# A routed expert layer behind two token layers on one core: only the last tile of each expert's row list is blanked, the result ring and the closing buffers are deeper, and two streams are woven in another order

## The edit

The fill of `x_rows` goes out. An expert's region grows by 128 rows, and once all batches are counted SyncE writes one tile of empty rows behind the last row of each expert's list (17 DMAs of 144 KB). Result tiles `ys` have eight slots, not four; they share their memory with the staging buffer of the weights. In the end four buffers of y (in the space of both weight tensors) and four of x take turns instead of two, and the first four loads of x are issued before the wait for the last result rows. The four strings of the weave are others.

```diff
 ORDER = dict(
-    tensor="araarrrrarrrararrararrarararrararrararr...
+    tensor="aaarrarrrrrrararrarrraararraararrarrara...
     ...                                # the other three likewise, same counts of letters
-            G.memset(empty_row[:, 0:D + NE], 0.0)
-            G.memset(empty_row[:, D + NE:ROW], 1.0).then_inc(rows_made, 1)
     ...
-            sc.wait_ge(rows_made, 1)
-            for e in range(NE):
-                sc.dma_start(x_rows[e * B * S:(e + 1) * B * S].rearrange("(r p) c -> p r c", p=P),
-                             empty_row[:].unsqueeze(1).broadcast_to([P, B * S // P, ROW])).then_inc(rows_empty, 16)
-            sc.dma_start(x_rows[N_ROWS:N_ROWS + P], empty_row[:]).then_inc(rows_empty, 16)
             sc.wait_ge(const_ready, 1)
     ...
-N_ROWS = NE * B * S
+REGION = B * S + P
+N_ROWS = NE * REGION
-Y_RING = 4
+Y_RING = 8
-        w_raw = sb("w_raw", [P, 2, WE])
+        w_in_ys = sb("w_in_ys", [P, Y_RING * D])
+        w_raw = w_in_ys[:, 0:2 * WE].rearrange("p (a c) -> p a c", c=WE)
-        ys = sb("m_ys", [P, Y_RING, D])
+        ys = w_in_ys[:].rearrange("p (a d) -> p a d", d=D)
-        y4 = [y_all[:, 4096 * i:4096 * i + 4096].rearrange(...) for i in range(2)]
+        y4 = [w[:].bitcast(F32)[:, i:i + NT * TOPK * D].rearrange(...)
+              for w in (w_lo, w_hi) for i in (0, NT * TOPK * D)]
+        x_end = [x_tok[0][:], x_tok[1][:]] + [...]      # halves of xs and of xr[1]
+        RING = 4
     # SyncE, before the tiles
+            sp.wait_ge(list_ready, 1)
+            end = table_row(mybir.EngineType.SP, 3, slice(0, NE), N_ROWS - P)
+            for e in range(NE):
+                sp.dma_start(x_rows[bass.ds(end[e], P)], xs[:, GROUP - 1, :]).then_inc(rows_empty, 16)
+            sp.dma_start(x_rows[N_ROWS:N_ROWS + P], xs[:, GROUP - 1, :]).then_inc(rows_empty, 16)
             for par in range(2):
                 sp.wait_ge(rows_out[par], 16 * NT * TOPK * B // 2)
-            sp.wait_ge(list_ready, 1)
+            sp.wait_ge(rows_empty, 16 * (NE + 1))
     # SyncE, the end
+            sp.wait_ge(sem["h_f"], at(B, "h_f", 0) + TILES)
+            for b in range(RING):
+                load_x(b)
             for u in range(Y_RING):
                 sp.wait_ge(ys_out[u], 16 * TILES // Y_RING)
-            for b in range(2):
+            for b in range(RING):
                 load_y(b)
             for b in range(B):
                 sp.wait_ge(sem["x_final"], b + 1)
-                sp.dma_start(rows(out[b:b + 1]), x_tok[b % 2][:]).then_inc(sem["x_out"], 16)
-                if b + 2 < B:
+                sp.dma_start(rows(out[b:b + 1]), x_end[b % RING]).then_inc(sem["x_out"], 16)
+                if b + RING < B:
                     sp.wait_ge(sem["x_out"], 16 * (b + 1))
-                    load_y(b + 2)
+                    load_x(b + RING)
+                    load_y(b + RING)
     # VectorE: where each list ends
+            V.scalar_tensor_tensor(table[0:1, 3, 0:NE], bank[7][0:1, 128:128 + NE], -1.0, first_row[0:1, 0, :], ALU.add, ALU.add)
```

More of the change, by code:

```diff
@@ L60 @@
 ORDER = dict(
[L61 to L64, removed]
+    tensor="aaarrarrrrrrararrarrraararraararrarrarararrraararararrraarrarararrraararaaraaarrrrrraarrrrraaaaarraaaaraaraaaaa",
+    vector="ararrrarrarrraararrrrraarraarararrarararraarrarararrarraarrararraarraraarrarararaarrrrarraararraaaaraaraaaaaraa",
+    scalar="aarrrrrraarrarrraraaarrraraararrrrarrrrrararrraarraaraaraaarrrraaarraaaaaraarararrarrarrrarrrraaaarraaaaaaarraa",
+    gpsimd="arrrrrarrarrrarrrrrraraarrarararrrarrrarraararrarraaraaaaraaaraarrraaararraraaaaaarraaraaaarraarrrrarraraararaa",
 )
@@ L94, in program @@
     y_rows = nc.dram_tensor("y_rows", (B * S * TOPK + 1, D), F32, kind="Internal").ap()
-    mid_token_layers(nc, t, x3, x_rows)
+    mid_token_layers(nc, t, x3)
     expert_layer(nc, t, x3, x_rows, y_rows, out)
@@ L118, in end, with mid_token_layers @@
         assert self.n == self.per, f"{self.n} links in a batch, not {self.per}"
-def mid_token_layers(nc, t, x3, x_rows):
+def mid_token_layers(nc, t, x3):
     with ExitStack() as ctx:
@@ L135, in mid_token_layers @@
         act_own = ctx.enter_context(nc.semaphore("act_own"))
-        rows_made = ctx.enter_context(nc.semaphore("rows_made"))
-        rows_empty = ctx.enter_context(nc.semaphore("rows_empty"))
         ident = sb("ident", [P, P])
@@ L175, in mid_token_layers @@
         tick = sb("tick", [P, 1])[:]
-        empty_row = sb("empty_row", [P, ROW])
         x_new = sb("x_new", [P, NT, D])
@@ L825, in _ @@
             batches_woven(sc, ORDER["scalar"], attention_ffn, rwkv_head, rwkv_tail)
-            sc.wait_ge(rows_empty, 16 * (NE + 1))
         @block.tensor
@@ L1207, in expert_layer @@
         const_ready = ctx.enter_context(nc.semaphore("m_const_ready"))
+        rows_empty = ctx.enter_context(nc.semaphore("m_rows_empty"))
         own_done = ctx.enter_context(nc.semaphore("m_own_done"))
@@ L1254, in expert_layer @@
         position = sb("m_position", [P, 2])
-        table = sb("m_table", [1, 3, 160], I32)
+        table = sb("m_table", [1, 4, 160], I32)
         x_tok = [sb(f"m_x_tok{i}", [P, NT, D]) for i in range(2)]
@@ L1269, in expert_layer @@
         s_g, s_h, s_hh, s_hl = (h[:, 0:2 * P].rearrange("p (a c) -> p a c", c=P) for h in (sg, hf, hh, hl))
-        ys = sb("m_ys", [P, Y_RING, D])
+        ys = w_in_ys[:].rearrange("p (a d) -> p a d", d=D)
         y_idx = sb("m_y_idx", [P, Y_RING], U32)
-        y_all = w_lo[:].bitcast(F32)
-        y4 = [y_all[:, 4096 * i:4096 * i + 4096].rearrange("p (i k d) -> p i k d", i=NT, k=TOPK) for i in range(2)]
+        y4 = [w[:].bitcast(F32)[:, i:i + NT * TOPK * D].rearrange("p (i k d) -> p i k d", i=NT, k=TOPK)
+              for w in (w_lo, w_hi) for i in (0, NT * TOPK * D)]
+        x_end = [x_tok[0][:], x_tok[1][:]] + [x[:, 0:NT * D].rearrange("p (a d) -> p a d", d=D) for x in (
+            xs[:, GROUP // 2:, :].rearrange("p a c -> p (a c)"), xr[1][:].rearrange("p a c -> p (a c)"))]
         yn = xr[0][:, :, 0:D]
@@ L1282, in bc, with all_in @@
             return ap.broadcast_to(shape)
+        def all_in(b):
+            return 32 * N_GROUPS + (32 if b % RING == 0 else 0) + 32 * (b // RING + 1)
+        RING = 4
         N_LOAD = 6
@@ L1323, in _, with load_x, load_y @@
                 sp.dma_start(xs[:, u, :], x_rows[N_ROWS:N_ROWS + P]).then_inc(xs_in[u // 2], 16)
+            def load_x(b):
+                sp.dma_start(x_end[b % RING], rows(x3[b:b + 1])).then_inc(xs_in[b % RING], 16)
+            def load_y(b):
+                sp.dma_start(y4[b % RING].rearrange("p i k d -> p i (k d)"),
+                             y_rows[b * S * TOPK + 1:(b + 1) * S * TOPK + 1].rearrange("(i p k) d -> p i (k d)", p=P, k=TOPK)).then_inc(xs_in[b % RING], 16)
+            sp.wait_ge(sem["h_f"], at(B, "h_f", 0) + TILES)
+            for b in range(RING):
+                load_x(b)
             for u in range(Y_RING):
                 sp.wait_ge(ys_out[u], 16 * TILES // Y_RING)
[L1328 to L1331, removed]
-            for b in range(2):
+            for b in range(RING):
                 load_y(b)
@@ L1350, in _ @@
             V.memset(before[:], 0.0)
+            V.memset(xs[:, GROUP - 1, 0:D + NE], 0.0)
+            V.memset(xs[:, GROUP - 1, D + NE:ROW], 1.0)
             V.memset(tiles[:, 2, :], 1.0)
@@ L1465, in _ @@
                 own.link(V.tensor_tensor(lists[:, c, 3:4], position[:, c:c + 1], lists[:, c, 3:4], ALU.subtract))
-                own.link(V.scalar_tensor_tensor(lists[:, c, 1:2], lists[:, c, 0:1], float(B * S // P), lists[:, c, 3:4], ALU.mult, ALU.add))
+                own.link(V.scalar_tensor_tensor(lists[:, c, 1:2], lists[:, c, 0:1], float(REGION // P), lists[:, c, 3:4], ALU.mult, ALU.add))
                 V.tensor_scalar(lists[:, c, 1:2], lists[:, c, 1:2], float(N_ROWS // P), None, ALU.min)
@@ L1531, in end @@
                 own.link(ins)
-                ve.wait_ge(x_in[b % 2], 8 * B + 32 * (b // 2 + 1))
-                V.tensor_tensor(x_tok[b % 2][:], x_tok[b % 2][:], yn, ALU.add).then_inc(sem["x_final"], 1)
+                ve.wait_ge(xs_in[b % RING], all_in(b))
+                V.tensor_tensor(x_end[b % RING], x_end[b % RING], yn, ALU.add).then_inc(sem["x_final"], 1)
             for b in range(B):
@@ L1544, in _ @@
             G.iota(y_row[:], [[TOPK * P, NT], [0, NE]], base=0, channel_multiplier=TOPK, allow_small_or_imprecise_dtypes=True)
-            G.iota(first_row[:], [[0, NT], [B * S, NE]], base=1, channel_multiplier=0, allow_small_or_imprecise_dtypes=True)
+            G.iota(first_row[:], [[0, NT], [REGION, NE]], base=1, channel_multiplier=0, allow_small_or_imprecise_dtypes=True)
             G.iota(steps[:], [[0, NE], [P, 32]], base=0, channel_multiplier=0, allow_small_or_imprecise_dtypes=True).then_inc(const_ready, 1)
@@ L1798, in _ @@
             for b in range(B):
-                pe.wait_ge(x_in[b % 2], 8 * B + 32 * (b // 2 + 1))
+                pe.wait_ge(xs_in[b % RING], all_in(b))
```

(2 more changed lines are left out.)

## The computation

```python
x = x + ln(attention(ln(x)))      # 16 heads, window of 128, plus a pooled remote part and a gate
x = x + ln(ffn(ln(x)))            # ternary weights, 1024 hidden
x = x + ln(rwkv(ln(x)))           # a scan over the tokens, 16 heads of 16
x = x + ln(moe(ln(x)))

def moe(x):                       # x: 4096 tokens x 256
    scores = sigmoid(x @ gate_w.T)                      # 16 experts
    _, idx = top_k(scores + gate_b, 4)
    w = take_along_axis(scores, idx); w = w / sum(w) * 2.5
    y = sum over the 4 experts e of a token: w_e * (silu(x @ w1_e) * (x @ w3_e)) @ w2_e
    return y + shared_expert(x)
```

## Where the time went without the edit

| | before |
|---|---|
| median of 3 runs | 2776.1 us |
| the profiled execution's own time | 2776.92 us |
| span of the profiled execution | 2775.1 us |
| PE, DVE, ACT, POOL busy | 1927.4, 1572.6, 847.5, 792.1 us |
| HBM read, written | 65.06 MB, 121.78 MB |

### One profiled run, no edit

One profiled execution on the slowest core, in us unless ns is written; L12 is line 12 of the kernel. 1 busy time (PEld: TensorE's weight loads), 2 busy tenths in 40 slices (PEclk: granted clock), 3 DMA queues, 4 the chain that ended last, 5 costly groups with the idle time before them and its releaser, 6 DMA issues. The chain is left out here.

```text
span 2775.1 us, 34488 instructions
## 1 busy us (share of the span) xinstructions
PE 1927.4 (69%) x10658; PEld 1206.9 (43%) x10659; DVE 1572.6 (57%) x3248; ACT 847.5 (31%) x1771; POOL 792.1 (29%) x627
## 2 busy tenths in 40 slices
PE   0003879978988988989979979976534446677665
PEld 0001545544544544544544544542134436666532
DVE  0201245966966966966966966966645534444433
ACT  0001334433433433433533523521023313333300
POOL 0000000431431431431431431432437733333310
PEclk9655679999999999999998998986566668878988
DMA  9996000000000000000000000000034423333345
GB/s 330 328 324 221 1 8 1 1 9 9 1 8 9 1 8 9 1 11 6 1 16 1 1 16 1 1 8 0 0 104 155 143 97 99 103 98 96 99 167 197
DMA packets 140821, 186.75 MB, mean 67 GB/s; under 512 B 12089, under 2 KB 127485, under 8 KB 140544
## 3 DMA queue, kind: packets, MB, share of 16 engines
q10 hardware_dynamic: 69104, 78.79, 8.9%
q1 hardware_dynamic: 58512, 70.32, 8.1%
q0 software_dynamic: 13056, 35.68, 3.3%
HBM read 65.06 MB, written 121.78 MB: 67 GB/s over the span
## 5 line engine op out<-in xcount | busy, mean ns | idle before, releaser
L562 DVE TENSOR_TENSOR_SCAN s_buf<-r_work,kvb 128x512 f32<-128x512 f32 x256 | 362.2, 1415 | 0.0
L662 POOL TENSOR_TENSOR p_buf<-s_buf,r_work 128x512 f32<-128x512 f32 x128 | 151.7, 1185 | 486.9 <-DVE s_buf L562 486.9
L662 POOL TENSOR_TENSOR r_work<-s_buf,r_work 128x512 f32<-128x512 f32 x128 | 165.0, 1289 | 228.7 <-DVE s_buf L562 228.7
L1567 POOL DMA_INDIRECT y_rows<-m_ys,m_y_idx x144 | 141.0, 979 | 262.3 <-ACT m_ys L1643 164.7
L722 ACT ACTIVATE probs<-bank_s,nmx 128x256 f32<-128x256 f32 (+1 forms) x512 | 187.0, 451 | 93.6 <-DVE nmx L425 90.0
L740 ACT ACTIVATE pt<-bank_s 128x1024 f32<-128x1024 f32 (+1 forms) x128 | 117.5, 918 | 250.0 <-PE bank_s L1001 250.0
L551 DVE TENSOR_TENSOR kvb<-r_work,bank 128x512 f32<-128x512 f32 x256 | 174.5, 682 | 24.4 <-PE bank L1119 14.0
L856 PE MATMUL bank_s<-xT,wqkv 128*128 128x512 f32 x128 | 63.6, 645 | 168.0 <-ACT xT L691 168.0
L425 DVE TENSOR_REDUCE nmx<-bank_s 128x4 f32<-128x1024 f32 (+1 forms) x128 | 138.2, 1080 | 63.4 <-PE bank_s L951 62.7
L627 POOL TENSOR_TENSOR rstd<-vare,mhalf 128x4 f32<-128x4 f32 x48 | 48.3, 1007 | 432.5 <-DVE vare L358 432.5
L1118 PE MATMUL bank<-v_hi,sel_v 128*128 128x512 f32 x256 | 137.7, 538 | 22.7 <-DVE kvb L551 14.8
(11 more groups left out here) (322 smaller groups left out, 4350.1 us busy)
## 6 DMA issues: line engine op xcount, KB each, us to landing
x_rows<-empty_row ACTq DMA_DIRECT2D x16, 4608.0 KB, 35.1
m_xs<-x_rows SPq DMA_DIRECT2D x146, 144.0 KB
w_lo<-y_rows SPq DMA_DIRECT2D x8, 2048.0 KB
m_x_tok<-x_after_rwkv SPq DMA_DIRECT2D x10, 512.0 KB
w_raw<-in_w SPq DMA_DIRECT2D x17, 256.0 KB
x_new<-in_x SPq DMA_DIRECT2D x8, 512.0 KB, 3.5
x_after_rwkv<-x_b SPq DMA_DIRECT2D x8, 512.0 KB, 3.7
out<-m_x_tok SPq DMA_DIRECT2D x8, 512.0 KB, 2.8
```

Of the source, the lines that this page charges most:

```text
L562: V.tensor_tensor_scan(s_buf[:, n % 2, 1:S + 1], dec[:, n // HD, :], kvb[:, n % 2, :], 0.0, ALU.mult, ALU.add).then_inc(sem["state"], 1)
L662: G.tensor_tensor(p_slot(n), s_buf[:, n % 2, 0:S], rf[:, n // HD, :], ALU.mult).then_inc(sem["rs"], 1)
L1567: G.indirect_dma_start(y_rows, bass.IndirectOffsetOnAxis(y_idx[:, u % Y_RING:u % Y_RING + 1], 0), ys[:, u % Y_RING, :], None, bounds_check ...
```

## A guess before measuring

Four stages were each taken as bounded by something else, among them ScalarE's fill issues, result-slot waits and closing loads; -180 - 15 + 4 - 38 - 35 = -264 gave 2512, rounded to 2515 us, range 2465 to 2560 (8 in 10).

## On the chip

New time over old: 0.8847, so faster.

The kernel takes 2453.2 us (median of 4 runs, 2451.3 to 2454.8) against 2773.3 us before (4 runs): a ratio of 0.8847, with a 95% interval of 0.8819 to 0.8875. That is 320 us less; the forecast was 2515 us with a range of 2465 to 2560.

What follows compares the result with a forecast made beforehand.

Steps and rivals of the forecast that it cites:

- the start: Before ScalarE's first activation: without fills it runs at about 90 us, 160 us saved, constants 20 us earlier; together -180 us.
- the batches: Batch loop, seven joined iterations: new chain orders move no work, allowed 2 us an iteration; -15 us, the least sure term.
- the end: Closing stage, eight batches: four buffers hide loads behind other batches, first y load stays, x loads moved ahead; -35 us.
- The term for the routing: Before the first tile loads: seventeen small writes and sixteen register reads stand ahead, partly behind the last scattered rows; about +4 us.
- the term for the expert tiles: Expert tiles: a ring of eight removes the result-slot wait; TensorE's own work and group-start stops stay; -38 us.
- The way it could have been slower: Seven joined iterations: new orders make engines wait on each other, 40 us more each, about 2807 us; slower given 0.01.

## Review

### Why the time came out lower than forecast

The forecast was 2515 us, 2465 to 2560, and the kernel came to 2453 us from 2773. The direction held, and three of the five terms came within about 6 us (the start, the batches, the end). The term for the routing was 9 us off, and the term for the expert tiles was sized at half of what it was. Without that miss of 41 us the time would have been 2494 us, inside the range; by itself it would have given 2474, so the smaller misses at the start and in the routing had their part in carrying it past the low end.

**The main cause of the gain** is that ScalarE no longer issues the 75 MB fill of the row lists. It could not do its first activation before 250.5 us, since nearly every one of its issues of 4.6 MB held it for 14.5 us, as long as such a transfer takes; now that activation comes at 64.4 us. With the fill put back on ScalarE, and nothing else, the kernel took 2625 us, 172 more; with the same bytes issued by SyncE, behind the first loads, it took 2461 us, 8 more. So it was the blocked engine and not the bytes as such, and some 164 us of this gain were to be had by moving the fill to an idle queue. The forecast had -180 us here (160 for the blocked queue and 20 for earlier constants) and -186 were measured. The constants landed 25 us earlier (38 us and not 63), and TensorE's first transposes came 25 us earlier with them (63.3 us and not 88.1); the other 161 us are the blocked queue. Those 25 us are what the fill cost as traffic beside the first loads; issued behind them, by SyncE, it spared them too.

**The step that failed** is the price of the eight result slots (the ring). With four, VectorE waits in the expert tiles until the result of four tiles ago has been written, and TensorE waits for VectorE's hf behind it; of this wait the forecast said: "a ring of eight removes it; TensorE's own work and its stops at each group's start stay: -38". It removed the wait, as forecast: TensorE's 47 us of waiting for hf in this stage fell to 0.8. But TensorE's own work did not stay. The same matmuls took 266 us of its time before and 234 after, with the granted clock at 0.84 and then 0.88, and the stage fell by 79 us and not 38. With a ring of four put back alone, the kernel took 2530 us, the work 277 us and the clock was 0.80; with a ring of eight alone in the old kernel, it took 2691 us where that stood at 2766, and the work was 233 us. The wait and its cause were read rightly; that the work would stay was wrong. The term was worth 46 us of waiting and 33 of longer work, and the forecast discounted even the 44 us that it had read.

The trace of the kernel before showed it. TensorE's timeline in one group of eight tiles of the kernel before (start, length, then the instruction):

```profile
2494.61 0.57 PE L1756 MATMUL mbank<-w_hi,m_xh 128*128 x1 [3.25 <-issue]
...
2499.86 0.28 PE L1756 MATMUL mbank<-w_hi,m_xh 128*128 x1
...
2503.27 0.28 PE L1756 MATMUL mbank<-w_hi,m_xl 128*128 x1
2505.56 0.33 PE L1763 MATMUL mbank<-m_ident,hf 128*128 128x128 f32 x1 [2.01 <-DVE hf L1483]
...
2506.39 0.28 PE L1756 MATMUL mbank<-w_hi,m_xh 128*128 x1
...
2506.83 0.42 PE L1756 MATMUL mbank<-w_hi,m_xh 128*128 x1
2507.05 0.42 PE L1756 MATMUL mbank<-w_lo,m_xh 128*128 x1
...
2509.61 0.41 PE L1756 MATMUL mbank<-w_lo,m_xh 128*128 x1
...
2511.10 0.28 PE L1756 MATMUL mbank<-w_hi,m_xh 128*128 x1
```

Where they are fast (0.28 us long), these matmuls start every 0.12 us. After a wait of 2.01 us for hf they do so for a moment and then start every 0.21 us (0.41 us long), the lower of the clock's two levels (1.2 and 2.4 GHz), for 3.2 us, before they are fast again. The slow stretch at the group's start, behind the pause of 3.25 us, lasts 5.1 us. A group of the kernel after has only the one at its start:

```profile
2172.01 0.57 PE L1767 MATMUL mbank<-w_hi,m_xh 128*128 x1 [4.30 <-issue]
2172.38 0.41 PE L1767 MATMUL mbank<-w_lo,m_xh 128*128 x1
...
2175.31 0.28 PE L1767 MATMUL mbank<-w_hi,m_xh 128*128 x1
2175.43 0.28 PE L1767 MATMUL mbank<-w_lo,m_xh 128*128 x1
...
2183.33 0.28 PE L1767 MATMUL mbank<-w_hi,m_xh 128*128 x1
```

It is slow for 3.2 us behind the pause of 4.30 us (where the program reads the group's numbers into registers), and then fast to the group's end; a group takes 17.2 us where it took some 22.

Over the whole stage, not every wait is followed by a slow stretch. Of 27 stops of more than 0.8 us ahead of the turning of hf in the kernel before, 8 are, with 23 us of slow matmuls in all; stops of 2 us are among both kinds. Behind the 18 groups' starts the slow stretches come to 73 us before and 55 after. So the kernel after has 41 us less of them, more than half of it behind the waits. Twelve matmuls of a tile take 2.56 us where they are slow and 1.41 where they are fast, so the 41 us cost about 18: an estimate, from these rows. The other 14 or so of the 33 us are not traced to a cause.

The Trainium skill, "TensorE: Matmul & The Clock Gate", section "HAM oscillation — how this bites in real kernels", describes a kernel in which a wait for data at every tile sends the clock back to the lower level each time. These traces agree for the pauses at the groups' starts (18 of 18, before and after), but for the shorter waits for hf only in 8 cases of 27. What the runs do not separate is a wait of the same length at an unchanged clock: both ring experiments move the two together.

**The orders of the chains.** The forecast allowed 2 us in each of the seven joined iterations for the new order of the two streams, 15 us in all, as its least sure term. The batches stage fell by 15.9 us. With the old orders put back alone, the new kernel took 2476 us, 23 more, and its stores lay 3.6 us further apart in each iteration. The size was hit by luck: nothing that the forecast read spoke for it.

**Before the tiles.** The seventeen small writes and the register reads were to cost 4 us. From the last scatter's start to the first tile load it took 6.7 us before and 8.6 after, so 2. The routing ahead of that was 7 us shorter, which the forecast did not have. With those two microseconds the stage took 225.5 us in the one trace before, 219.4 to 220.5 in all seven others, among them one that differs from before only in the ring and in the memory that it shares. Whether that place in memory or the one execution explains it stays open.

**The end.** Four buffers in place of two were to hide the closing stage's loads behind the other batches, for 35 us. The stage fell by 36.5 to 87.7. With two buffers put back alone it was at 123.6 us again and the kernel at 2494. The forecast counted the early loads of x in the same term; that kernel still had two of them and gained nothing, and beside four buffers no run tests them.

**The sum.** Start -6, orders -1, routing -9, tiles -41, end -1.5 against the forecast: of the 58 us that were missed, 41 are the one term. The forecast named the orders as its least sure term, and these came out as allowed; a range that reached 50 us below it had no room for a miss of 41 us in the tiles with 17 more beside it.

**The way it could have been slower** (40 us more in each joined iteration from the new orders) did not come: the iterations got 2 us shorter, 204.0 us where they had taken 205.9.

### What to carry to other kernels

A DMA issue is work of the engine that issues it, and a large one can hold that engine for as long as the transfer takes: put bulk traffic on a queue whose engine has nothing to do, and look there before cutting the bytes. Where a wait of TensorE is taken away, look at the matmuls behind it too: read their spacing in the timeline over the whole stage, count where it is nearly doubled, and price the waits and the slow stretches together; one group alone would have misled here, as only 8 waits of 27 had such a stretch. Where a stage alternates buffers and the trace shows TensorE waiting for the loads, try more buffers first: here the closing stage was 36 us longer with two buffers than with four, though its first loads of x went out early in both.

### What the runs showed of the hardware

An issue by ScalarE or SyncE of a 4608 KB write took a median of 14.5 and 14.2 to 14.5 us, and 4608 KB in 14.5 us are 326 GB/s, the rate of the transfers themselves (the profile shows 324 to 330 GB/s in the first three slices of the kernel before). The shortest took 0.5 us: it is not the issue as such that is long. Behind them even an issue of 144 KB took 14.07 us. The Trainium skill, "DMA: Bandwidth & Descriptors", section "Issuing engines are not separate DMA queues", says that DMAs from several engines only save the sequencer's time to start them, "which is usually small relative to the DMA itself"; here that time was as long as the transfer, 235 us on ScalarE, and issuing from SyncE instead was worth 164 us (2625 us against 2461). Its other half, that they share the DMA engines, agrees: with the fill running beside them, the constants landed at 62 to 63 us, without it at 38.

While ScalarE issued the fill, an issue on SyncE of a small load took 1.2 us, as in this row of the kernel with the fill back on ScalarE:

```profile
6.75 1.21 SPq L250 DMA_DIRECT2D mhalf<-in_c_mhalf  x1
```

In the kernel after, the same issue took 0.43 us:

```profile
4.26 0.43 SPq L247 DMA_DIRECT2D mhalf<-in_c_mhalf  x1
```
